# Reordering the four instruction queues of a fused feed-forward / latent-attention / feed-forward block

### Which function is being tuned?

```python
def ffn(x):                                  # x [tokens, 256]
    logits = repeat(sigmoid(x @ router_W.T), 2) + biases        # 64 values a token
    top_v, top_i = top_k(logits, 8)
    gating = scatter(top_v, top_i) / sum(top_v) * 8
    return x @ base_W.T + 2.0 * ((x @ A.T) * gating) @ B.T
def attn(x):                                 # 16 heads, 128 + 64 rotary dims
    q   = rmsnorm(x @ w_qa.T, g_qa) @ w_qb.T # 192 latents
    ckv = x @ w_kva.T                        # 64 latents, 64 rotary
    kv  = rmsnorm(ckv[:64], g_kva) @ w_kvb.T
    ...                                      # rotary, causal softmax, values
    return out @ w_o.T
x = x + 0.5 * ffn(layernorm(x))
x = x + attn(layernorm(x))
x = x + 0.5 * ffn(layernorm(x))
```

### What was edited?

All four lists are written in another order. Ahead of the attention: one of two groups of warming matmuls goes, `gate_f` of the two tiles alternates on VectorE, both `lora_f` stand ahead of `absorb`, ScalarE does `turn_x_q.0.0` ahead of `rotary_w.0.0` and `absorb.0.0`, and VectorE does `raw.0.0` and `latents.0.0` ahead of `rotary_w.0.2`. At the end: `add_p.0.0`, `norm_b.0`, `turn_x_b.0.0`, `route_b.0.0` and most of `gate_b.0` stand among the last groups of tile 1's softmax, and `lora_b.0.0` stands ahead of `turn_h_b.1.0`. `base` gets the two waits of `route`, as it may now come first to need them.

```diff
--- before.py
+++ after.py
@@ -60,47 +60,49 @@
 
 ORDER = {
     "tensor": """
-        warm.0.4 warm.0.4 turn_x_f.0.0 turn_x_f.1.0 route_f.0.0 base_f.0.0 warm.0.1 route_f.1.0 base_f.1.0 turn_h_f.0.0
-        lora_f.0.0 absorb.0.0 absorb.1.0 absorb.0.1 turn_x_q.0.0 absorb.1.1 qkv.0.0 absorb.0.2 absorb.1.2 turn_h_f.1.0
-        latents.0.0 absorb.0.3 lora_f.1.0 chunk.0.0 absorb.1.3 chunk.0.1 turn_x_q.1.0 turn_q.0.0 keys.0.0 chunk.0.2
-        qkv.1.0 chunk.0.3 latents.1.0 scores.0.0 turn_q.0.1 chunk.1.0 scores.0.1 keys.1.0 turn_q.0.2 wvo.0.0 scores.0.2
-        turn_q.0.3 chunk.1.1 scores.0.3 turn_p.0.0 turn_q.1.0 wvo.0.1 chunk.1.2 turn_p.0.1 scores.1.0 scores.1.1
-        turn_p.0.2 values.0.0 turn_q.1.1 chunk.1.3 values.0.1 turn_p.0.3 turn_q.1.2 scores.1.2 scores.1.3 values.0.2
-        values.0.3 turn_p.1.0 wvo.0.2 turn_q.1.3 turn_p.1.1 scores.1.4 wvo.0.3 turn_p.1.2 scores.1.5 values.1.0
-        turn_p.1.3 values.1.1 values.1.2 scores.1.6 scores.1.7 turn_p.1.4 project.0.0 values.1.3 turn_p.1.5 project.0.1
-        turn_p.1.6 values.1.4 values.1.5 values.1.6 turn_p.1.7 project.1.0 values.1.7 turn_x_b.0.0 project.1.1
-        project.1.2 project.1.3 route_b.0.0 turn_x_b.1.0 route_b.1.0 base_b.0.0 base_b.1.0 turn_h_b.0.0 turn_h_b.1.0
-        lora_b.0.0 lora_b.1.0
+        warm.0.4 turn_x_f.0.0 warm.0.1 turn_x_f.1.0 route_f.0.0 base_f.0.0 route_f.1.0 turn_h_f.0.0 turn_h_f.1.0
+        base_f.1.0 lora_f.0.0 lora_f.1.0 absorb.0.0 absorb.1.0 turn_x_q.0.0 absorb.0.1 qkv.0.0 absorb.1.1
+        latents.0.0 absorb.0.2 absorb.1.2 turn_x_q.1.0 chunk.0.0 absorb.0.3 absorb.1.3 chunk.0.1 qkv.1.0
+        keys.0.0 turn_q.0.0 chunk.0.2 latents.1.0 scores.0.0 turn_q.0.1 chunk.0.3 scores.0.1 turn_q.0.2
+        chunk.1.0 wvo.0.0 chunk.1.1 scores.0.2 turn_q.0.3 keys.1.0 chunk.1.2 turn_p.0.0 turn_q.1.0 scores.0.3
+        chunk.1.3 scores.1.0 scores.1.1 turn_q.1.1 turn_p.0.1 wvo.0.1 wvo.0.2 values.0.0 values.0.1 turn_p.0.2
+        scores.1.2 turn_q.1.2 scores.1.3 turn_p.0.3 wvo.0.3 values.0.2 values.0.3 turn_p.1.0 turn_q.1.3
+        scores.1.4 scores.1.5 turn_p.1.1 project.0.0 turn_p.1.2 project.0.1 scores.1.6 turn_p.1.3 values.1.0
+        values.1.1 values.1.2 values.1.3 turn_p.1.4 scores.1.7 turn_x_b.0.0 turn_p.1.5 project.1.0 turn_p.1.6
+        values.1.4 route_b.0.0 turn_p.1.7 values.1.5 values.1.6 values.1.7 project.1.1 project.1.2 project.1.3
+        turn_x_b.1.0 turn_h_b.0.0 route_b.1.0 base_b.1.0 base_b.0.0 lora_b.0.0 turn_h_b.1.0 lora_b.1.0
     """,
     "scalar": """
-        turn_x_f.0.0 gate_f.0.0 turn_x_f.1.0 gate_f.1.0 turn_h_f.0.0 absorb.0.0 rotary_w.0.0 turn_x_q.0.0 absorb.0.1
-        rotary_w.0.1 rotary_w.0.2 turn_h_f.1.0 latents.0.0 squares.0.0 rotary_w.0.3 absorb.0.2 chunk.0.0 absorb.0.3
-        chunk.0.1 keys.0.0 turn_x_q.1.0 turn_q.0.0 chunk.0.2 squares.1.0 latents.1.0 chunk.0.3 turn_q.0.1 exps.0.0
-        chunk.1.0 turn_q.0.2 keys.1.0 exps.0.1 turn_q.0.3 exps.0.2 wvo.0.0 chunk.1.1 turn_q.1.0 turn_p.0.0 exps.0.3
-        turn_p.0.1 wvo.0.1 chunk.1.2 turn_p.0.2 turn_q.1.1 exps.1.0 o.0.0 exps.1.1 turn_p.0.3 chunk.1.3 turn_q.1.2
-        exps.1.2 turn_p.1.0 o.0.1 exps.1.3 turn_p.1.1 turn_q.1.3 wvo.0.2 turn_p.1.2 wvo.0.3 exps.1.4 turn_p.1.3 exps.1.5
-        turn_p.1.4 exps.1.6 exps.1.7 turn_p.1.5 turn_p.1.6 o.1.0 o.1.1 turn_p.1.7 o.1.2 o.1.3 turn_x_b.0.0 gate_b.0.0
-        turn_x_b.1.0 gate_b.1.0 turn_h_b.0.0 turn_h_b.1.0
+        turn_x_f.0.0 gate_f.0.0 turn_x_f.1.0 gate_f.1.0 turn_h_f.0.0 turn_h_f.1.0 turn_x_q.0.0 rotary_w.0.0
+        absorb.0.0 rotary_w.0.1 squares.0.0 absorb.0.1 latents.0.0 rotary_w.0.2 turn_x_q.1.0 absorb.0.2
+        chunk.0.0 absorb.0.3 rotary_w.0.3 chunk.0.1 keys.0.0 turn_q.0.0 chunk.0.2 latents.1.0 turn_q.0.1
+        squares.1.0 chunk.0.3 exps.0.0 turn_q.0.2 chunk.1.0 exps.0.1 chunk.1.1 turn_q.0.3 keys.1.0 wvo.0.0
+        chunk.1.2 turn_q.1.0 exps.0.2 chunk.1.3 turn_p.0.0 exps.0.3 turn_p.0.1 turn_q.1.1 exps.1.0 wvo.0.1
+        wvo.0.2 turn_p.0.2 o.0.0 turn_q.1.2 exps.1.1 turn_p.0.3 exps.1.2 o.0.1 wvo.0.3 turn_p.1.0 turn_q.1.3
+        exps.1.3 turn_p.1.1 exps.1.4 turn_p.1.2 exps.1.5 turn_p.1.3 exps.1.6 o.1.0 turn_p.1.4 turn_p.1.5
+        exps.1.7 turn_x_b.0.0 turn_p.1.6 gate_b.0.0 turn_p.1.7 o.1.1 o.1.2 o.1.3 turn_x_b.1.0 turn_h_b.0.0
+        gate_b.1.0 turn_h_b.1.0
     """,
     "vector": """
-        norm_f.0.0 norm_f.0.1 shift_f.0.0 norm_f.1.0 norm_f.1.1 shift_f.1.0 gate_f.0.0 gate_f.0.1 gate_f.0.2 gate_f.0.3
-        gate_f.0.4 gate_f.0.5 gate_f.0.6 gate_f.1.0 gate_f.1.1 gate_f.1.2 gate_f.1.3 add_f.0.0 gate_f.1.4 norm_q.0.0
-        norm_q.0.1 gains.0.0 shift_q.0.0 rotary_w.0.0 gate_f.1.5 absorb.0.0 rotary_w.0.1 absorb.0.1 gate_f.1.6
-        rotary_w.0.2 raw.0.0 rotary_w.0.3 latents.0.0 add_f.1.0 norm_q.1.0 key_rotary.0.0 norm_q.1.1 absorb.0.2
-        rotate.0.0 shift_q.1.0 keys.0.0 absorb.0.3 rotate.0.1 keys_low.0.0 raw.1.0 key_rotary.1.0 latents.1.0 scores.0.0
-        rotate.0.2 rotate.0.3 keys.1.0 scores.0.1 rotate.1.0 keys_low.1.0 invert.0.0 scores.0.2 invert.0.1 scale_p.0.0
-        scores.0.3 scale_p.0.1 invert.0.2 turn_q.1.0 rotate.1.1 wvo.0.0 scale_p.0.2 scores.1.0 invert.0.3 wvo.0.1
-        rotate.1.2 scores.1.1 scale_p.0.3 turn_q.1.1 invert.1.0 scale_p.1.0 o.0.0 invert.1.1 scores.1.2 scores.1.3
-        rotate.1.3 turn_q.1.2 scale_p.1.1 invert.1.2 o.0.1 scale_p.1.2 invert.1.3 scale_p.1.3 scores.1.4 turn_q.1.3
-        wvo.0.2 wvo.0.3 scores.1.5 invert.1.4 scale_p.1.4 scores.1.6 invert.1.5 scale_p.1.5 scores.1.7 invert.1.6
-        invert.1.7 scale_p.1.6 scale_p.1.7 add_p.0.0 norm_b.0.0 o.1.0 shift_b.0.0 o.1.1 o.1.2 norm_b.0.1 o.1.3 add_p.1.0
-        shift_b.1.0 norm_b.1.0 gate_b.0.0 norm_b.1.1 gate_b.0.1 gate_b.0.2 gate_b.0.3 gate_b.0.4 gate_b.0.5 gate_b.1.0
-        gate_b.0.6 gate_b.1.1 gate_b.1.2 gate_b.1.3 gate_b.1.4 gate_b.1.5 gate_b.1.6 add_b.0.0 add_b.1.0
+        norm_f.0.0 norm_f.0.1 norm_f.1.0 shift_f.0.0 norm_f.1.1 shift_f.1.0 gate_f.0.0 gate_f.0.1 gains.0.0
+        gate_f.1.0 gate_f.1.1 gate_f.0.2 gate_f.1.2 gate_f.0.3 gate_f.1.3 gate_f.0.4 gate_f.1.4 gate_f.0.5
+        gate_f.0.6 gate_f.1.5 gate_f.1.6 add_f.0.0 add_f.1.0 norm_q.0.0 norm_q.0.1 norm_q.1.0 shift_q.0.0
+        rotary_w.0.0 rotary_w.0.1 norm_q.1.1 shift_q.1.0 raw.0.0 absorb.0.0 absorb.0.1 latents.0.0 rotary_w.0.2
+        key_rotary.0.0 rotary_w.0.3 absorb.0.2 rotate.0.0 keys.0.0 absorb.0.3 raw.1.0 rotate.0.1 latents.1.0
+        rotate.0.2 keys_low.0.0 scores.0.0 key_rotary.1.0 scores.0.1 keys.1.0 rotate.0.3 rotate.1.0 invert.0.0
+        scale_p.0.0 scores.0.2 wvo.0.0 rotate.1.1 keys_low.1.0 turn_q.1.0 invert.0.1 scores.0.3 scale_p.0.1
+        invert.0.2 scale_p.0.2 rotate.1.2 scores.1.0 scores.1.1 turn_q.1.1 invert.0.3 wvo.0.1 rotate.1.3
+        invert.1.0 scale_p.0.3 o.0.0 scores.1.2 scale_p.1.0 invert.1.1 turn_q.1.2 scale_p.1.1 scores.1.3 wvo.0.2
+        wvo.0.3 scores.1.4 invert.1.2 scale_p.1.2 turn_q.1.3 invert.1.3 o.0.1 invert.1.4 scores.1.5 scale_p.1.3
+        invert.1.5 add_p.0.0 scores.1.6 shift_b.0.0 scale_p.1.4 norm_b.0.0 norm_b.0.1 invert.1.6 scale_p.1.5
+        o.1.0 scores.1.7 scale_p.1.6 invert.1.7 scale_p.1.7 gate_b.0.0 gate_b.0.1 gate_b.0.2 o.1.1 gate_b.0.3
+        o.1.2 gate_b.0.4 o.1.3 gate_b.0.5 add_p.1.0 shift_b.1.0 norm_b.1.0 gate_b.0.6 norm_b.1.1 gate_b.1.0
+        gate_b.1.1 gate_b.1.2 gate_b.1.3 gate_b.1.4 gate_b.1.5 gate_b.1.6 add_b.0.0 add_b.1.0
     """,
     "gpsimd": """
-        norm_f.0.0 norm_f.1.0 norm_q.0.0 rotary_w.0.0 rotary_w.0.1 rotary_w.0.2 rms.0.0 rotary_w.0.3 rotate.0.0
-        norm_q.1.0 rotate.0.1 rms.1.0 rotate.0.2 rotate.0.3 rotate.1.0 rotate.1.1 rotate.1.2 rotate.1.3 norm_b.0.0
-        norm_b.1.0
+        norm_f.0.0 norm_f.1.0 norm_q.0.0 rotary_w.0.0 rotary_w.0.1 rms.0.0 rotary_w.0.2 rotate.0.0 rotary_w.0.3
+        rotate.0.1 rotate.0.2 norm_q.1.0 rms.1.0 rotate.0.3 rotate.1.0 rotate.1.1 rotate.1.2 rotate.1.3
+        norm_b.0.0 norm_b.1.0
     """,
 }
 
@@ -754,6 +756,8 @@
 
             def base(name, t):
 
+                pe.wait_ge(ffn_w_loaded, 16)
+                pe.wait_ge(ln[name]["xT_ready"], t + 1)
                 for k in range(KH):
                     mm(sum_ps[name][t][:, 0:H], ln[name]["xT"][:, k, tile_cols(t)], fw[:, k, RA:FW], start=(k == 0), stop=False)
 
```

### What did one profiled run look like?

The page is one execution under the profiler, slowest core; times in us unless marked ns, Lnnn a source line. Parts: engine busy times, 40 slices in busy tenths (PEclk is TensorE's granted clock), DMA queues, the critical chain, the costliest instruction groups (busy, mean ns, idle before and its releaser), DMA issues.

```text
span 87.8 us, 1811 instructions; the slowest of 8 cores (84.3 to 87.8 us)
## 1 busy us (share of the span) xinstructions
PE 75.1 (86%) x592; PEld 59.4 (68%) x592; DVE 58.0 (66%) x237; ACT 47.6 (54%) x139; POOL 25.2 (29%) x49
## 2 busy tenths in 40 slices
PE   5979659659299999996999999999999999995760
PEld 5938339437166767884786886977779898884530
DVE  0354815293628691699568999999987676339850
ACT  6012203062380647676989987999694946322210
POOL 2080004055185386259503433051000000304000
PEclk9999995795555699999999999999999999999999
DMA  1899899999984000000000000000000000000003
GB/s 47 225 183 333 251 261 215 316 287 288 335 336 175 30 0 0 0 0 4 7 0 0 0 7 4 0 4 0 0 0 7 0 0 0 0 0 0 0 0 119
DMA packets 2504, 7.54 MB, mean 86 GB/s; under 512 B 256, under 2 KB 832, under 8 KB 2368
## 3 DMA queue, kind: packets, MB, share of 16 engines
q1 hardware_dynamic: 2496, 7.44, 28.9%
HBM read 7.18 MB, written 0.26 MB: 85 GB/s over the span
## 4 chain that ended last, share of the span: by engine, by line
PE 54%; DMA 17%; DVE 12%; SPq 7%; issue 4%; ACT 2%; DVEq 0%
DMA rotary_raw<-in_rotary 17%; PE bank L745 13%; PE bank L842 10%; PE bank L869 9%; PE bank L900 7%; SPq L274 7%; PE bank L823 5%; PE bank L915 3%; PE bank L767 3%; PE bank L918 2%; DVE kc L597 2%; DVE qr L648 1%; PE bank L782 1%; PE bank L808 1%; DVE kc L600 1%
## 5 line engine op out<-in xcount | busy, mean ns | idle before, releaser
L439 ACT ACTIVATE qb_nope<-qb_nope,low 128x128 f32<-128x128 f32 (+1 forms) x32 | 14.3, 452 | 0.2 <-DVE low L659 0.2
L659 DVE CUSTOM_DVE_ANT_0 qb_nope<-bank,consts 128x128 f32<-128x128 f32 (+1 forms) x32 | 9.7, 352 | 2.6 <-issue 2.0
L341 POOL TENSOR_TENSOR qr<-qnat,consts 128x256 f32<-128x256 f32 x8 | 6.1, 762 | 12.0 <-ACT qnat L422 12.0
L448 ACT COPY probT<-bank 128x512 f32<-128x512 f32 x12 | 7.0, 586 | 4.3 <-PE bank L745 4.2
L674 DVE TENSOR_TENSOR qb_nope<-qb_nope,inv 128x512 f32<-128x512 f32 x12 | 8.7, 732 | 0.1
L808 PEld LDWEIGHTS bank<-wk_raw,qb_nope 128*64 128x64 f32 x128 | 6.6, 206 | 2.1 <-issue 2.1
L808 PE MATMUL bank<-wk_raw,qb_nope 128*64 128x64 f32 x128 | 7.6, 302 | 0.0
L422 ACT ACTIVATE qnat<-bank,rms 128x512 f32<-128x512 f32 x8 | 5.5, 688 | 3.8 <-PE bank L842 3.8
L745 PE MATMUL bank<-consts,qb_nope 128*128 128x128 f32 x48 | 7.5, 279 | 0.0
L345 POOL TENSOR_TENSOR qnat<-qr 128x256 f32<-128x256 f32 x8 | 6.0, 746 | 3.6 <-DVE qr L648 3.5
L900 PE MATMUL bank<-probT,kc 128*64 128x128 f32 x96 | 7.0, 281 | 0.0
(11 more groups left out here) (149 smaller groups left out, 188.1 us busy)
## 6 DMA issues: line engine op xcount, KB each, us to landing
wo_t<-in_wo_t SPq DMA_DIRECT2D x1, 2048.0 KB, 21.4
qb_nope<-in_qb_nope SPq DMA_DIRECT2D x2, 768.0 KB, 10.4
rotary_raw<-in_rotary SPq DMA_DIRECT2D x2, 512.0 KB, 13.1
wk_raw<-in_wk SPq DMA_DIRECT2D x1, 512.0 KB, 6.4
wv_raw<-in_wv SPq DMA_DIRECT2D x1, 512.0 KB, 16.1
fw<-in_ffn_w SPq DMA_DIRECT2D x1, 352.0 KB, 5.1
qkv_wt<-in_qkv_w SPq DMA_DIRECT2D x1, 320.0 KB, 9.1
x_sb<-in_x SPq DMA_DIRECT2D x1, 256.0 KB, 2.9
```

The lines of the kernel that those rows point to most:

```text
L341: nc.gpsimd.tensor_tensor(qr1[:, n % 2], qnat[:, n % QBUF, :, KL:KD], cos_t[:, t, :].unsqueeze(1).broadcast_to([P, HG, DR]), ALU.mult).the ...
L439: last = nc.scalar.activation(prob[:, n % BUF, part], neg[:, n % BUF, part], ACT.Exp, scale=-1.0, bias=low[:, t, h:h + 1], accum_out=den[: ...
L448: nc.scalar.copy(probT[:, n % BUF, :], probT_ps[:]).then_inc(probT_ready, 1)
L659: last = nc.vector.tensor_tensor_reduce(neg[:, n % BUF, part], score_ps[n % 2][:, part], mask[:, S - width:S], 1.0, BIG, ALU.add, ALU.min, ...
```

### How fast was the old version?

| what | value |
|---|---|
| time, median of 3 runs (lowest to highest) | 89.48 us (89.43 to 90.53) |
| span of the profiled execution, slowest core | 87.8 us |
| spans of the 8 cores | 84.3 to 87.8 us |
| TensorE matmul busy | 75.1 us (86%) |
| VectorE / ScalarE / GpSimd busy | 58.0 / 47.6 / 25.2 us |
| matmul busy in 10-20, 20-30 us | 6.38, 8.30 us |
| matmul busy in 30-40, 40-50, 50-60, 60-70 us | 9.80, 9.13, 10.00, 10.00 us |
| matmul busy in 70-80, 80-88 us | 9.31, 3.94 us |
| mean granted TensorE clock in 20-30 us | 0.50 |
| bytes moved by DMA | 7.54 MB, nearly all ahead of 30 us |

### What happened to the run time?

The edit saved 3.4% of the run time.

The changed kernel takes 86.99 us (85.97 us at the lowest) against 90.2 us of the kernel before, both medians of five runs. In one of the five executions of the changed kernel, 92.91 us, one half of the chip's cores was slower at a lower clock, and the ratio leaves it out. The ratio is 0.9655 with a 95% interval of 0.9598 to 0.9712, so 3.1 us go. The forecast was 1.7 us.

What follows compares the result with a forecast made beforehand. TensorE was taken to bound the kernel from about 30 to 77 us, so gains of 1.2 us ahead and 0.5 us net at the end sum to 1.7 us; forecast 87.8 us, range 85.9 to 89.9 us.

Steps and rivals of the forecast that it cites:

- the stretch that had been put at nothing: From about 30 to 77 us: the change moves TensorE's work about but removes only a few warming matmuls; no gain there.
- Bound by TensorE, so it can gain only ahead and behind: From about 30 to 77 us TensorE is busy 9.1 to 10 of every 10 us; gains only outside that stretch.
- The front, forecast at 1.2 us: Ahead of the full stretch: both first-FFN tiles finish early, so tile 1's normalization and transposes spare the first chunks; 1.2 us.
- The raw latents were to come 3 to 4 us earlier: Ahead of the chunks: with both copies put first, latents come some 3 to 4 us earlier, though little of that survives.
- the queries' input, ready near 15.7 us before: ScalarE copies the transposed queries at 18.05 us, behind a rotary weight's cast, though their input is ready near 15.7.
- the loss of one warming group: In TensorE's list: the change removes only a few warming matmuls; no size was given.
- The end, forecast at 0.5 us: At the end: tile 0's routing and lora leave the tail; 0.5 us net gain.
- Half of the last lora and one add were to go: In the tail: half of the last lora's 1.13 us goes, and one add.
- 0.3 us of matmuls moved into the full stretch: Set against the end's gain: some 0.3 us of matmuls enters the stretch where TensorE is full.
- The clock: half right: Whole kernel: slowest core sets the time; one core caught as before, half speed 20 to 30 us, 3.3 us longer.
- The way to a slower time: Tile 0's add, norm, gate starve TensorE 2 us; half clock adds 1.5: about 91.3 us; 0.09 for slower by over 2%.

### Why was the prediction right in direction and half in size?

**The main cause.** The kernel became 3.1 us faster (ratio 0.9655, 0.9598 to 0.9712) because the middle of the attention, from behind tile 0's third chunk to behind the transposition of tile 1's third probability group, takes 2.57 us less TensorE time for the same stages: 27.99 us before, 27.66 less 2.24 us of earlier work after, on every core. Two parts of it are shown. The stages whose matmuls fill 64 columns of the array stand in 3 runs instead of 7 there, and one run costs 0.30 us at its borders, which makes 1.2 us; with seven more such runs in the changed kernel, by TensorE's order alone, 2.5 us of time were lost again, of which these borders make 2.1 us and new waits the rest. And the transposition of tile 1's keys no longer stands where its input isn't ready; moved alone in the kernel before, it shortened the middle by 0.77 us on all cores. The remaining 0.6 us is read from the traces and not tested: 0.33 us is a wait in the same place that stayed when the keys alone were moved and is gone in the changed kernel, and some 0.3 us is small waits between stages. Grouping alone, in TensorE's list of the kernel before, shortened middle and late by only 0.26 us, as new waits took the rest. In both kernels the clock is full all through the middle.

**The time came near the forecast by luck.** The forecast, 87.8 us, was added up from 1.2 us ahead of the attention and 0.5 us at the end. These two gave 0.65 us gained and 0.06 us lost on the slowest core, and 2.57 us came from the stretch that had been put at nothing.

**"Bound by TensorE, so it can gain only ahead and behind": wrong, and this is the step that failed.** TensorE was busy in 9.1 to 10 of every 10 us, and the prediction took that for work that can't shrink. TensorE's busy share stayed at 86%, but in the rows the next matmul's record starts before the last one's modelled end, so 0.1 us lost at a change of stage is still counted as busy. The start-to-start time gives it: 1.02 us for one `wvo` stage alone, 1.78 us for two together. The Trainium skill, page TensorEngine Tiling (Array Packing), section Key Properties, says that a change of tiling mode drains TensorE. No run here shows which mode a matmul is in, but the times agree with it: 0.20 us instead of 0.11 us into a 64-column stage and 0.10 us more out of it, and between `wvo` and `values`, both 64 columns wide, nothing is lost. The 0.87 us wait for the keys stood in the trace of the kernel before, and could have been seen.

**The front, forecast at 1.2 us: 0.65 us on the slowest core, nothing on the middle one.** The raw latents were to come 3 to 4 us earlier, as two copies were put first; they came at 23.79 us instead of 22.99. The prediction took the queries' input, ready near 15.7 us before, as if it stayed there. But in the new order TensorE does tile 1's transposition and base projection ahead of tile 0's lora, and both loras ahead of the queries: tile 0's lora started at 15.95 us instead of 12.04, the transposition that feeds the queries at 19.85 us instead of 14.99, and the copy of the raw latents waited 2.86 us for TensorE. The prediction also named the loss of one warming group and gave it no price. Without the group the clock rose to full for good only at 20.4 to 23.4 us; before that five of the eight cores had it for a short while between 8 and 14 us, and tile 1's four base matmuls took 1.75 to 1.95 us in place of the 1.06 us of full pace. With the group put back into the changed kernel the ratio to the kernel before was 0.9487 instead of 0.9655, 1.5 us less, and five of eight cores reached the middle at 31.0 to 31.3 us, against 32.7 at best. Even then the raw latents came at 20.5 to 22.5 us, at best 0.4 us ahead of the earliest core before. The Trainium skill, page TensorE: Matmul & The Clock Gate, section Part 1: The HAM clock gate, says that the throttled clock is the default and activity releases it. The trace agrees in so far as on the slowest core TensorE waited 2.56 us up to 13.36 us, ran at half pace from there with hardly a gap, and got the full clock at 23.4 us. Planted alone in the kernel before, the new front gave no gain (ratio 1.011, 0.9971 to 1.025), though 0.8 us of its time is a wait where the old middle joins, and the wait for the keys stayed at 0.9 us.

**The end, forecast at 0.5 us: 0.06 us lost.** Half of the last lora and one add were to go, some 0.8 us, against 0.3 us of matmuls moved into the full stretch. Neither size held. From the last values stage on 0.29 us went, of which 0.20 us is tile 0's transposition, only moved ahead. Half a lora saved nothing: before, tile 0's lora ran while ScalarE copied tile 1's input for the same stage, and now TensorE waits for that copy, 1.42 us from transposition to last matmul in both. The stretch ahead of it took in tile 0's transposition and route, 0.77 us from their starts to the next stages', and grew by 0.35 us net, with two runs of 64-column stages fewer to offset them. From the last projection matmul to the end of the span it was 9.33 us before and 9.25 us after: tile 1's own chain sets the tail.

**The clock: half right.** One core was expected to be caught by the half clock as before. In fact all cores were at half pace for most of the time up to 20.4 us and later, so they differ less: 1.5 us instead of 3.5. It brought the slowest one closer to the median, which is why the time, set by the slowest, fell more than the fixed 2.5 us (2.57 + 0.29 - 0.35).

**The way to a slower time** that was feared, tile 0's second routing on VectorE starving the last softmax groups by 2 us, didn't occur: the stretch grew by the 0.35 us named, and the half clock had ended by 23.4 us on every core.

### What carries over to other kernels?

On an engine that looks full, read start-to-start times of the same stage with different neighbours, not busy time; where matmuls that fill half of the array's columns alternate with full ones, count the changes between them and put the halves together, and move the other engines' lists along, or the gain turns into waits. A short stage that waits in a fixed order is worth moving: here its new place alone saved 0.8 us of the stretch. When a copy is put first in one engine's list, check that its input is still as early, and when a stage is to leave the tail, ask what it was hiding. Price what a change takes out at the very start, such as warming work: 4 matmuls cost 1.5 us here by their absence.

### What did the runs show of the hardware that was not expected?

- A run of matmuls of 64 columns (128*64 in the rows) between stages of 128 columns costs 0.30 us, whether it holds 8 matmuls or 32: 94 ns in, 50 ns at the first pair, 100 ns out, 56 ns in the first transposition behind it. The starts of matmuls in the kernel before, the changed one and the one with the runs broken up agree on it within a few ns.
- The granted clock in the records reads 1.00 up to the first recorded change, also where matmuls run at half pace: core 7 of the changed kernel has a mean of 1.000 with 2.23 us for four qkv matmuls at 21.5 us, where core 5 with the warming group back takes 1.34 us at 19.13 us, behind a recorded rise at 18.6 us.
- From the third chunk on, the length of each stretch agreed within 0.03 us between the eight cores of an execution; nearly all of the spread between cores (3.5 us before) arises ahead of it.
